# Layer norms in two parts, own banks for the last weighings, folding in waits, another order of the first loads

**Profile.** How to read it: one execution, slowest core, us unless ns; L and a number is a source line. 1 busy time by engine, 2 the same in 40 slices (tenths; PEclk the granted TensorE clock), 3 DMA queues, 4 the chain that set the end, 5 groups by cost and what they waited for, 6 DMA issues and landing times.

```text
span 1012.4 us, 23591 instructions
## 1 busy us (share of the span) xinstructions
PE 871.0 (86%) x8334; PEld 707.3 (70%) x8334; DVE 562.0 (56%) x1750; ACT 415.2 (41%) x1203; POOL 338.0 (33%) x388
## 2 busy tenths in 40 slices
PE   4899999969896699999997679999976766999992
PEld 3666666755675699999975457666655545999992
DVE  3867767641484721111138597888885676433333
ACT  2665666724242123232324467666664541001110
POOL 1422222001110511111132787988881522411111
PEclk9999999989796799999989799999999886999997
DMA  8687778690000689988742055677564002899984
GB/s 228 204 236 238 212 214 238 193 268 25 1 1 1 241 339 375 333 322 332 281 146 78 2 185 185 195 210 207 166 200 115 2 2 87 320 374 324 333 302 141
DMA packets 98981, 198.77 MB, mean 196 GB/s; under 512 B 21512, under 2 KB 71952, under 8 KB 90064
## 3 DMA queue, kind: packets, MB, share of 16 engines
q1 hardware_dynamic: 92160, 175.83, 53.4%
q10 hardware_dynamic: 2992, 11.58, 3.7%
q0 software_dynamic: 3744, 10.26, 2.6%
HBM read 148.80 MB, written 48.84 MB: 195 GB/s over the span
## 4 chain that ended last, share of the span: by engine, by line
PE 58%; DVE 17%; DMA 7%; ACT 7%; issue 6%; POOL 2%; SPq 2%; DVEq 1%; POOLq 0%; ACTq 0%
PE lower L1105 16%; PE upper L1115 12%; DMA arena<-bounce 5%; PE upper L703 5%; PE upper L664 4%; ACT arena L1295 4%; PE upper L1078 3%; PE upper L879 2%; PE upper L769 2%; PE lower L617 2%; DVE turned_probs L1609 2%; DVE arena L1590 2%; DVE x L2073 1%; PE lower L725 1%; PE upper L788 1%
## 5 line engine op out<-in xcount | busy, mean ns | idle before, releaser
L1105 PEld LDWEIGHTS lower<-arena 128*128 128x128 f32 x1472 | 171.2, 192 | 5.9 <-DVE arena L2010 3.4
L1105 PE MATMUL lower<-arena 128*128 128x128 f32 x1472 | 172.2, 275 | 2.7 <-DVE arena L2010 2.7
L703 PE MATMUL upper<-wkv,arena 128*128 128x256 f32 x512 | 127.0, 391 | 0.0
L1115 PE MATMUL upper<-arena 128*128 128x256 f32 x552 | 126.4, 379 | 0.0
L2251 POOL DMA_INDIRECT ytok<-arena,dest x46 | 44.1, 958 | 244.1 <-DVE arena L2024 222.5
L1115 PEld LDWEIGHTS upper<-arena 128*128 128x128 f32 x552 | 101.5, 190 | 12.0
L703 PEld LDWEIGHTS upper<-wkv,arena 128*128 128x128 f32 x512 | 93.0, 190 | 21.6 <-issue 11.1
L1500 ACT ACTIVATE arena<-lower,arena 128x128 f32<-128x128 f32 x184 | 52.4, 367 | 128.2 <-PE lower L1105 128.2
L2147 POOL TENSOR_TENSOR arena<-arena 128x512 f32<-128x512 f32 x64 | 68.2, 1079 | 49.6 <-DMA arena<-in_ctxT_dram 45.8
L1609 DVE STREAM_TRANSPOSE turned_probs<-arena 128x512 f32<-128x512 f32 x120 | 81.0, 694 | 0.7 <-ACT arena L1295 0.6
L1295 ACT ACTIVATE arena<-lower,arena 128x257 f32<-128x257 f32 x128 | 59.0, 475 | 28.8 <-DVE arena L1590 28.8
(11 more groups left out here) (262 smaller groups left out, 1542.1 us busy)
## 6 DMA issues: line engine op xcount, KB each, us to landing
arena<-in_ew_dram SPq DMA_DIRECT2D x69, 1024.0 KB, 6.8
bounce<-turned_probs SPq DMA_DIRECT2D x60, 512.0 KB, 3.0
arena<-bounce SPq DMA_DIRECT2D x240, 128.0 KB, 3.6
arena<-in_ew_dram SPq DMA_DIRECT2D x23, 512.0 KB, 8.4
arena<-in_ctxT_dram ACTq DMA_DIRECT2D x11, 1028.0 KB, 7.7
xslot<-zero SPq DMA_DIRECT2D x2, 2967.0 KB, 18.2
arena<-xslot SPq DMA_DIRECT2D x46, 129.0 KB, 4.3
arena<-in_ctxT_dram SPq DMA_DIRECT2D x5, 1028.0 KB, 7.4
```

Source lines behind the costliest of these rows:

```text
L703: ins = mm(bank[4][:, w * D:w * D + D], dctx[k2][:, c, j2, w * P:w * P + P], wkv[l][:, c, D:2 * D], start=(c == 0), stop=(c == KC - 1))
L1105: ins = mm(bank[1 + half][:, i * P:i * P + P], ew[k][:, at:at + P], exT[k % 2][:, c, :], start=(c == 0), stop=(c == KC - 1))
L1115: ins = mm(bank[4 + k % 2][:, 0:D], eh[k % 2][:, i, :], ew[k][:, at:at + D], start=(i == 0), stop=(i == nh - 1))
```

**Old kernel.**

| | before |
|---|---|
| median of 3 runs | 1018.28 us (1016.42 to 1022.98) |
| profiled execution, its own time | 1014.34 us |
| its span in the profile | 1012.4 us |
| TensorE busy (matmul) | 871.0 us, 86% |
| VectorE busy | 562.0 us, 56% |
| ScalarE busy | 415.2 us, 41% |
| GpSimd busy | 338.0 us, 33% |
| granted TensorE clock, mean | 0.934 of full |

**Computes.**

```python
def _layernorm(x, axis=-1, eps=1e-05):
    m = jnp.mean(x, axis=axis, keepdims=True)
    v = jnp.var(x, axis=axis, keepdims=True)
    return (x - m) / jnp.sqrt(v + eps)

x = x + _L0_xattn_ref(_layernorm(x), ctx, ctx, mask, Wq, bq, ...)   # cross attention, 16 heads, 257 keys
x = x + _L0_attn_ref(_layernorm(x), Wqkv, conv_w, ..., W_out, b_out) # compressed keys; real part of a 2D FFT of the output
x = x + _L0_ffn_ref(_layernorm(x), router_w, w1, b1, w2, b2)         # 8 experts, top 2, hidden 1024
x = x + _L1_xattn_ref(_layernorm(x), ctx, Wq, Wk, Wv, Wo, ...)       # cross attention with RMS norms and rotation
x = x + _L1_attn_ref(_layernorm(x))                                  # causal self attention without weights
x = x + _L1_ffn_ref(_layernorm(x), w_gate, w1, w3, w2)               # 8 gated experts, top 2, hidden 512
```

**Change tried.** Each norm's rows are split into a first and a second part (`FIRST_PART`, the tiles in the first). The first part's mean, root, scale and rows are issued within the stage ahead, the second part after its last tile. The turns, the copies and what reads them follow by pairs of tiles, in banks that are free at that place (`TURN_BANKS`). In the three weighings after the last slot each writes a bank of its own (`DRAINED`), the output of the tile before the last moves behind them, and the transposes of the output weights, or the first turns of the second self attention, stand in the wait for the joined rows. The rest of the folding no longer waits for x. The first query projection goes by halves of the rows, the mask's loads stand ahead of the last keys' columns, and the addition of the output bias moves from before the first slots into the slots of the first tile.

```diff
+        FIRST_PART = (4, 6, 6, 4, 6, 6)
+        DRAINED = (3, 2, 7)
+        TURN_BANKS = {0: (0, 1, 2, 3), 1: (0, 1, 2, 0), 2: (4, 5, 6, 4), 3: (0, 1, 2, 3), 5: (0, 1, 4, 5)}
...
         @block.sync
-            sp.dma_start(x[:, :, :], io["x"].rearrange("(t p) d -> p t d", p=P)).then_inc(x_loaded, 16)
+            for h in range(2):
+                half = slice(h * NT // 2, (h + 1) * NT // 2)
+                sp.dma_start(x[:, half, :], ...).then_inc(x_loaded[h], 16)
...
         @block.tensor
                 def weigh(n, k, j, it):
+                    to = bank[5]
...
-                    after(pe, q["outc"], b)
+                    if isinstance(n, int) and n == NT:
+                        to = bank[DRAINED[j]]
+                    else:
+                        after(pe, q["outc"], b)
...
             def cross(l, early=False, while_joining=None):
...
-                project(NT, 0, 0)
                 for j in range(-WEIGH_AHEAD):
                     weigh(NT, 0, j, None)
+                output(NT - 2, 1)
+                while_joining()
                 output(NT - 1, 0)
...
             def self_short():
+                for b in range(4):
+                    turn_pair(1, b)
                 pe.wait_ge(q["wfc"], 3)
-                pe.wait_ge(ln_copied, 8)
+                pe.wait_ge(x_ready, 1)
+                pe.wait_ge(ln_copied, 6)
                 for i in range(8):
+                    if i == 4:
+                        pe.wait_ge(ln_copied, 8)
                     project(i)
...
                 along_channels(NT - 1)
+                pe.wait_ge(q["masked"], NT)
+                turn_pair(2, 0)
                 along_tokens(NT - 1)
+                turn_pair(2, 1)
+                pe.wait_ge(q["ptc"], NT)
+                turn_pair(2, 2)
...
-            turn_xn(0)
-            cross(0)
+            cross(0, while_joining=turn_output)
             fold_output()
-            turn_xn(1)
             self_short()
-            turn_xn(2)
             experts(0, 2)
             turn_gates()
             cross(1, early=True)
-            turn_xn(3)
-            cross(1)
-            self_gram()
-            turn_xn(5)
+            cross(1, while_joining=lambda: self_gram("first turns"))
+            self_gram("rest")
             experts(1, 5)
...
         @block.vector
+            def ln_second(s, between=None):
+                dve.wait_ge(x_ready, s)
+                mine(stats(NT - 1))
+                ln_mean(s, 1)
+                if between is not None:
+                    between()
+                ln_scale(s, 1)
+                ln_rows(s, *part(s, 1))
...
                 def slot(n, k, j, it):
+                    if isinstance(n, int) and n == NT - 1 and j == 1:
+                        ln_mean((1, 4)[l], 0)
+                    if isinstance(n, int) and n == NT - 1 and j == 2:
+                        ln_scale((1, 4)[l], 0)
+                        ln_rows((1, 4)[l], 0, 3)
+                    if isinstance(n, int) and n == NT - 1 and j == 3:
+                        ln_rows((1, 4)[l], 3, FIRST_PART[1])
...
-                merge(NT, 0, 0, None)
-                added(NT - 2)
-                for j in range(1, -MERGE_AHEAD):
+                for j in range(-MERGE_AHEAD):
                     merge(NT, 0, j, None)
                 join(NT - 1, 1)
+                added(NT - 2)
                 added(NT - 1)
```

More of the change, by code:

```diff
@@ L302, in perceiver_block, with part @@
         rope_q = ropew[:, 0:32]
+        FIRST_PART = (4, 6, 6, 4, 6, 6)
+        def part(s, g):
+            return (0, FIRST_PART[s]) if g == 0 else (FIRST_PART[s], NT)
+        DRAINED = (3, 2, 7)
         KEYS_AHEAD = (2, 8)
@@ L608, in _, with turn_pair, cross @@
             mm = nc.tensor.matmul
[L610 to L621, removed]
+            def turn_pair(s, b):
+                pe.wait_ge(ln_norm, 8 * s + 2 * b + 2)
+                if TURN_BANKS[s][b] in TURN_BANKS[s][:b]:
+                    pe.wait_ge(ln_copied, 4 * TURNS[s] + TURN_BANKS[s].index(TURN_BANKS[s][b]) + 1)
+                for t in range(2):
+                    for c in range(KC):
+                        ins = nc.tensor.transpose(bank[TURN_BANKS[s][b]][:, (2 * t + c) * P:(2 * t + c + 1) * P],
+                                                  (xrow if s in (2, 5) else xn)[:, 2 * b + t, c * P:c * P + P], ident)
+                ins.then_inc(ln_turned, 1)
+            def cross(l, early=False, while_joining=None):
                 q = xs[l]
@@ L657, in keys @@
                         elif w == 0:
-                            after(pe, q["kc"], b2)
+                            after(pe, q["kc"], b2 - 1 if early else b2)
                         for c in range(KC):
@@ L662, in keys @@
                             else:
-                                o, a, v = bank[6][:, w * D:w * D + D], ctxb[k2][:, c, j2 * S + w * P:j2 * S + w * P + P], wkv[l][:, c, 0:D]
+                                o, a, v = bank[6 + b2 % 2 if early else 6][:, w * D:w * D + D], ctxb[k2][:, c, j2 * S + w * P:j2 * S + w * P + P], wkv[l][:, c, 0:D]
                             ins = mm(o, a, v, start=(c == 0), stop=(c == KC - 1))
@@ L673, in turn_keys @@
                     after(pe, q["tc"], b2)
+                    if isinstance(b2, int) and b2 == 0:
+                        pe.wait_ge(q["kc"], 6)
                     pe.wait_ge(q["krope"], b2 + 1)
@@ L754, in weigh @@
                     b = batch(n1, j1)
+                    to = bank[5]
                     pe.wait_ge(q["vc"], b + 1)
                     pe.wait_ge(q["recip"], b + 1)
-                    after(pe, q["outc"], b)
-                    if j == OUT_SLOT and not (isinstance(n, int) and n < 2):
-                        pe.wait_ge(q["xa"], n - 1)
+                    if isinstance(n, int) and n == NT:
+                        to = bank[DRAINED[j]]
+                    else:
+                        after(pe, q["outc"], b)
+                        if l == 0 and isinstance(n, int) and b == 0:
+                            pe.wait_ge(both_xs["lastvalues"], 2)
+                        if j == OUT_SLOT and not (isinstance(n, int) and n < 2):
+                            pe.wait_ge(q["xa"], n - 1)
                     if late(n1, j1):
@@ L787, in output @@
                     for c in range(KC):
-                        ins = mm(bank[5][:, 0:D], joined[:, c, :], wo[l][:, c, :], start=(c == 0), stop=(c == KC - 1))
+                        ins = mm(bank[5 if merged else DRAINED[0]][:, 0:D], joined[:, c, :], wo[l][:, c, :], start=(c == 0), stop=(c == KC - 1))
                     ins.then_inc(both_xs["ow"], 1)
@@ L804, in cross @@
                     for i in range(4):
-                        m, h = divmod(i, 2)
+                        h, m = divmod(i, 2)
+                        if m == 0:
+                            turn_pair(0, 2 * h)
+                            turn_pair(0, 2 * h + 1)
                         pe.wait_ge(ln_copied, 4 * 0 + 2 * h + 2)
-                        after(pe, q["qc"], i - 1)
+                        after(pe, both_xs["qc"], i - 1)
                         for c in range(KC):
@@ L826, in cross @@
                     for t in range(NT):
+                        if t % 4 == 0:
+                            turn_pair(3, t // 2)
+                            turn_pair(3, t // 2 + 1)
                         pe.wait_ge(ln_copied, 4 * 3 + t // 2 + 1)
-                        after(pe, q["qc"], t - 1)
+                        pe.wait_ge(both_xs["qc"], 4 + t - 1)
                         for c in range(KC):
@@ L845, in cross, with turn_output @@
                     slots(pe, slot, -1)
-                project(NT, 0, 0)
                 for j in range(-WEIGH_AHEAD):
                     weigh(NT, 0, j, None)
+                output(NT - 2, 1)
+                while_joining()
                 output(NT - 1, 0)
+            def turn_output():
+                q = selfs[0]
+                pe.wait_ge(wa_loaded, 64)
+                for o in range(KC):
+                    for i in range(KC):
+                        ins = nc.tensor.transpose(bank[6][:, o * D + i * P:o * D + i * P + P], wout[:, i, o * P:o * P + P], ident)
+                ins.then_inc(q["foldw"], 1)
             def fold_output():
                 q = selfs[0]
[L854 to L859, removed]
+                pe.wait_ge(xs[0]["outc"], QB * NT)
                 for o in range(KC):
@@ L866, in fold_output @@
                     for o in range(KC):
-                        ins = mm(bank[5 + i][:, 0:D], woT[:, o, i * P:i * P + P],
+                        ins = mm(bank[(6, 4)[i]][:, 0:D], woT[:, o, i * P:i * P + P],
                                  const[:, C_CS + o * D:C_CS + o * D + D], start=(o == 0), stop=(o == KC - 1))
@@ L1042, in turn_back @@
                     ins.then_inc(q["backw"], 1)
-                turn(0)
-                turn(1)
+                if part == "first turns":
+                    turn(0)
+                    turn(1)
```

(121 more changed lines are left out.)

119 lines of the change are left out of this document (76 added, 43 removed).

**Estimate beforehand.** Nothing is saturated where the change acts; serial chains over TensorE, ScalarE and VectorE end each stage. Savings of 25 us less 3 given back make 22, 1018.3 to 996 us, 8 times in 10 between 986 and 1010.

**Effect.** New time over old: 0.9762, so faster.

| | before | after |
|---|---|---|
| median | 1019.25 us (6 runs, 1016.42 to 1022.98) | 994.84 us (6 runs, 991.91 to 999.12) |
| ratio of the runs | | 0.9762, 95% interval 0.9725 to 0.9798 |
| profiled execution, its own time | 1014.34 us | 998.02 us |
| its span in the profile | 1012.4 us | 996.2 us |
| VectorE busy | 562.0 us, 56% | 564.5 us, 57% |

So the traces are read by stretches here.

What follows compares the result with a forecast made beforehand.

Steps and rivals of the forecast that it cites:

- The drains: End of each cross attention: three last weighings in own banks, output behind them, 8.15 us becomes 4.6; 3.5 us saved each.
- Folding and norm ahead of the first self attention: From last output's end to projections, 12.3 us: folding partly into waits, three quarters of norm beside the rest; 4.5 us saved.
- The second self attention: From the second cross attention's last output to the products, 5.3 us: first two tiles normed and turned beforehand; 4.5 us saved.
- The norm ahead of the first router: Turns take 3.69 us, three of four pairs can go earlier; with shorter statistics about 3 us saved.
- The norm ahead of the second router: Three of four pairs of turns can go earlier; with shorter statistics about 2.5 us saved.
- The norm behind the first experts: Norm after the first experts: perhaps 2 us saved.
- The first loads: Order of the first loads at the kernel's start: 1.5 us saved.
- Given back for VectorE's early rows amid the last batches: VectorE does the norm's first part where its transposes feed the bounce through memory: 3 us lost.
- The way to slower named in the forecast: Early rows delay late batches' transposes and maxima, TensorE waits before an early turn: 1030 us; slower given 0.04.

**Why the prediction was right in time and not in all its terms.**

The forecast was 996 us, from a sum of 25 us over eight terms less 3 given back; measured were 994.84, 24.4 us less than before. The total holds, and the main cause with it: the seams between the stages were serial chains, and work was taken off them. In the traces the stretches at the seams became 18.2 us shorter in sum. Half of that, 9.0 us, lies at the ends of the two cross attentions: in the last three weighings with a bank each, and in the way to the first self attention, where the folding of its output weights moved forward. The other half, 9.2 us, lies at the seams where the first parts of the norms now run beside the stage ahead.

With the five norms behind the first made whole again and everything else left as changed, the kernel took 1014.43 us against 995.59, 18.8 more. That is not the split's share of the gain, but about twice it: the first half stayed in that run (9.4 us), and the other seams became 9.5 us longer than in the kernel before. At both routers the order by pairs, which stayed as changed, then puts 24 router matmuls at half pace ahead of the last pair's turn.

That the total came out within 2 us is partly luck, as the single terms err in both directions.

Stretches of the traces, each from one instruction's start or end to another's, in us:

| stretch | before | changed | norms whole | last weighings in one bank |
|---|---|---|---|---|
| last VectorE transpose of probabilities to last output, first cross attention | 16.36 | 13.18 | 13.37 | 20.65 |
| last output to first projection of the first self attention | 14.37 | 11.01 | 10.48 | 10.69 |
| last token transform to end of the first router | 13.15 | 7.49 | 15.64 | 6.23 |
| end of the first experts to first values of the second cross attention | 58.70 | 58.13 | 62.57 | 58.29 |
| last VectorE transpose to last output, second cross attention | 16.55 | 14.04 | 13.99 | 19.00 |
| last output to first weighing of the second self attention | 12.40 | 7.41 | 12.84 | 8.23 |
| last weighing to last turn back there | 1.38 | 3.81 | 1.82 | 3.80 |
| from there to the end of the second router | 13.44 | 13.04 | 15.75 | 13.03 |
| sum | 146.35 | 128.11 | 146.46 | 139.92 |

An output, a projection, the first values and a first weighing count here at their start, everything else at its end. A second trace of the changed kernel sums to 126.3 us, 20.0 less than before.

- **The drains, the three weighings after the last slot of each cross attention (3.5 us each forecast): 3.2 and 2.5, with the right mechanism.** The forecast had the 8.15 us up to the last output become 4.6 in own banks. From the first weighing to the last output they are 4.56 us in both drains. What it left out lies ahead of the first weighing, where the probabilities from memory come last and TensorE idles for 1.00 and 1.77 us. From VectorE's last transpose it is 8.62 and 9.48 us to this point now; it was 8.21 and 8.40 to the output that stood ahead of the weighings before. Own banks also make room for the early rows. With the weighings in one bank again the kernel took 1003.88 us, 8.3 more, and both drains were longer than before the change (20.65 and 19.00 against 16.36 and 16.55): VectorE's early rows stood ahead of the merges, and the three rounds of the first drain ran at a granted clock of 0.50, where it was 1.00 before.
- **Folding and norm ahead of the first self attention (4.5): 3.4, but not by the norm.** The forecast counted three quarters of this norm as running beside the rest. With the norm whole this stretch took 10.48 us, between the 11.01 and 9.45 of the two traces of the changed kernel, so no gain from the split shows. The earlier folding, which stayed in that run, is the likely cause, and it was not taken out by itself. ScalarE forms the second part's root behind two copies of turned rows, and TensorE stands at the last pair's turn for 2.16 us although the projections of the first half could run. In the first norm, too, VectorE idled 3.31 us for a root that stood behind a copy in ScalarE's line. The Trainium skill (TensorE: Matmul & The Clock Gate, "Architectural detail: the array is 16× 32×32, not 1× 128×128", on engine queues) has ScalarE and VectorE take their queues strictly in order; the traces agree.
- **The second self attention (4.5): 5.0,** up to its first weighing. The forecast had the first products no longer wait for the norm, and they begin 1.06 us behind the start of the last output now (767.22 less 766.16), where they began 6.45 behind it. VectorE's masking ahead of the weighing still waits behind the norm's second part.
- **The norm ahead of the first router (3): 5.7, as a term was left out.** The forecast took off the turns and the statistics alone, and these gave its 3.0 us: the way to the turns that end last went from 4.26 to 3.82 us, and these turns from 3.68 (all sixteen) to 1.11 (the last four). But the router's matmuls came forward too. Behind the last copy stood 32 of them for 4.53 us; now 8 stand there for 1.87, another 2.7 us. The other 24 fit ahead of the last pair's turn as they run at full pace: 2.74 us, against 5.13 with the norm whole. With this norm alone whole the kernel took 1004.55 us, 9.0 more. With matmuls of no use in TensorE's wait on top of that it took 997.75, and the stretch shrank from 15.64 to 11.88 us at a granted clock of 0.93 instead of 0.59, with the turns starting as late as without them.
- **The norm ahead of the second router (2.5): lost, minus 2.0** (0.4 won behind the last turn back, 2.4 lost ahead of it). VectorE and TensorE, both in order, take the early scale, rows and turn ahead of the stage's last merge and last turn back. The turn back's input was ready by 810.64 us, and it began at 812.72. Then the clock is at half (0.50 of full from 813.80 to 826.80 us; 0.78 in this stretch of the kernel before), and 24 router matmuls of 4.92 us stand ahead of the last pair's turn, whose rows were ready 5 us before. Both traces of the changed kernel show this, and no run undid it by itself.
- **The norm behind the first experts (2): 0.6.** The turns came 3.7 us and the queries 5.3 us earlier, but the query projection became 2.0 us longer (8.01 to 9.99), with turns of the second part in its middle, and the chain goes by the keys. Their inverse roots stand in ScalarE's line behind the copy of the norm's last turns, and began 32.9 us after the end of the experts, where they began at 32.4 before.
- **The first loads (1.5): nothing shown.** The keys began 0.6 us later than before in one trace of the changed kernel and 0.35 earlier in the other, and with the start put back the kernel took 991.27 us, not more than the changed one's 995.59. The first turn now stands behind the wait for three weight loads, and its rows were ready by 9.8 us while the turn began at 11.18.
- **Given back for VectorE's early rows amid the last batches (3): nothing there,** since these rows fall into the wait for memory. The way to the first of the three weighings is no shorter with the norms whole (8.81 and 9.42 us, against 8.62 and 9.48). The give-back came at the end of the second self attention instead.

The way to slower named in the forecast, an in-order TensorE held up before an early turn, did occur, at 2.4 us in one place and not at every seam.

What stays open: the medians differ by 24.4 us and the seams in the traces give 18.2 to 20.0, and no trace places the rest. The 32 slots of the first cross attention, from the first keys to the last VectorE transpose, took 174.9 us in the trace of before and 177.6 to 181.2 in all seven traces of kernels with the change, the one with its start put back too. The traced execution of before lies 5 us below the median of its runs, so this may be the spread between executions; before was traced only once. The stretch between the first projection and the last token transform, 83.1 us before and 79.9 after, was 83.1 and 80.0 in two kernels that do the same up to its last microseconds, so its 3 us belong to no part of the change that was tried.

**What to carry to other kernels.**

Work between two stages is worth splitting by rows where its inputs come tile by tile: only the part that needs the last tile stays in the chain, and a TensorE that is fed through the seam also keeps its clock (0.93 against 0.59 here). Place each early piece by the order of every in-order engine: in VectorE's wait for something else, behind TensorE's last urgent matmul, and never ahead of the chain that the seam is waiting for. When moving work into a drain, first look at which wait ends last there (here a transfer through memory), because that decides whether the moved work is free. And undo a part as a whole, order included: a piece put back into the new order can cost more than it had gained.

**What the runs showed of the hardware.**

- An idle TensorE came back at half pace, and matmuls whose results nobody reads prevented it. After 4.42 us of idle, 12 transposes took 2.79 us and 24 router matmuls 5.13; with the wait filled 1.92 and 2.74, at a mean granted clock of 0.59 and 0.93 (its two levels are 1.2 and 2.4 GHz). The Trainium skill (TensorE: Matmul & The Clock Gate, "Part 1: The HAM clock gate") says that "the default state is throttled, and activity releases the throttle"; both traces agree.
- At the very start the granted clock reads 1.00 in the rows (12.30 to 16.00 us in the kernel before) while 16 transposes take 3.65 us, as long as the 3.69 at the first router of that kernel, where it reads 0.50 (318.46 to 322.15 us). Durations are the safer evidence there.
